# Two waits on SyncE between the context loads and the loads of the later weights

## The edit

Behind the issues of the two context loads SyncE waits until both have landed. The 16 other loads are issued after that, in the same order as before. The matmuls keep their own waits.

```diff
                 load(sp, k.ctx[:], tokens(d["ctx"]), k.ctx_loaded)
                 load(sp, k.ctxT[:], tokens(d["ctxT"]), k.ctxT_loaded)
+                sp.wait_ge(k.ctx_loaded, 16)
+                sp.wait_ge(k.ctxT_loaded, 16)
                 load(sp, k.router[:], d["router"].rearrange("k p e -> p k e"), k.router_loaded)
                 load(sp, k.rscale[:], d["rscale"], k.rscale_loaded)
                 load(sp, k.escale[:], d["escale"].broadcast_to([P, E0]), k.escale_loaded)
```

## What the kernel has to compute

```python
x = x + _L0_attn_ref(_layernorm(x), ...)          # gated delta rule, 16 heads
x = x + _L0_xattn_ref(_layernorm(x), ctx, ctx)
x = x + _L0_ffn_ref(_layernorm(x), ...)           # 8 experts, top 2
...                                               # second layer: the same three parts

def _L0_xattn_ref(q, k, v):
    scaled = jnp.einsum('bsd,bse->bde', q, k) * scale
    attn = jax.nn.softmax(scaled, axis=1)
    return jnp.einsum('bde,bse->bsd', attn, v)
```

## Where the time went without the edit

| | |
|---|---|
| median of 3 runs | 1921.51 us (1921.26 to 1928.65) |
| profiled execution, its own time | 1919.34 us |
| its span | 1917.6 us |
| granted TensorE clock, mean | 0.861 of full speed |
| TensorE matmul busy | 1605.6 us (84%) |
| VectorE busy | 1212.2 us (63%) |
| ScalarE busy | 650.2 us (34%) |
| HBM read | 69.50 MB |

### Its profile

The page is one execution under the profiler, slowest core; times in us unless marked ns, Lnnn a source line. Parts: engine busy times, 40 slices in busy tenths (PEclk is TensorE's granted clock), DMA queues, the critical chain, the costliest instruction groups (busy, mean ns, idle before and its releaser), DMA issues. The chain is left out here.

```text
span 1917.6 us, 28997 instructions
## 1 busy us (share of the span) xinstructions
PE 1605.6 (84%) x10600; PEld 1184.6 (62%) x10600; DVE 1212.2 (63%) x2168; ACT 650.2 (34%) x1140; POOL 401.3 (21%) x598
## 2 busy tenths in 40 slices
PE   4997999799899898897997999926999658566887
PEld 3675677676677577676776777825555447244543
DVE  2665876875776786677669667434232463777884
ACT  1553454344344334343432444302111122334440
POOL 0161250801702503405306100000000011002220
PEclk7997899789888888888987998867999867687999
DMA  1343314013023012112121120052000000000000
GB/s 54 118 111 116 74 54 106 1 63 97 1 84 75 27 58 75 52 33 75 53 77 30 53 80 1 7 188 103 0 1 1 5 14 1 1 1 0 1 1 22
DMA packets 107335, 91.74 MB, mean 48 GB/s; under 512 B 86024, under 2 KB 92560, under 8 KB 104144
## 3 DMA queue, kind: packets, MB, share of 16 engines
q1 hardware_dynamic: 107216, 89.99, 15.9%
HBM read 69.50 MB, written 20.47 MB: 47 GB/s over the span
## 5 line engine op out<-in xcount | busy, mean ns | idle before, releaser
L1573 PE MATMUL ps<-xT,wf 128*128 128x512 f32 x640 | 302.7, 606 | 20.2 <-DVE hd_qT L1140 7.5
L1573 PEld LDWEIGHTS ps<-xT,wf 128*128 128x128 f32 x640 | 116.1, 195 | 135.0 <-issue 103.2
L1943 DVE SCALAR_TENSOR_TENSOR hd_bp<-ps,w,hd_E 128x512 f32<-128x512 f32 (+1 forms) x256 | 137.6, 609 | 71.9 <-PE ps L1617 56.6
L1140 DVE SCALAR_TENSOR_TENSOR hd_vT<-ps,wf,hd_vT 128x510 f32<-128x510 f32 (+2 forms) x192 | 140.1, 743 | 8.3 <-ACT hd_vT L1817 3.7
L1654 PE MATMUL ps<-hd_wo,hd_gT 128*128 128x256 f32 x512 | 133.5, 408 | 2.3 <-DVE x L2013 2.3
L1238 POOL TENSOR_TENSOR h_inv_inv<-h_inv_inv,h_inv_prod 128x31 f32<-128x31 f32 (+15 forms) x217 | 124.7, 575 | 17.1 <-POOL h_inv_prod L1235 0.2
L1218 POOL TENSOR_TENSOR h_inv_low<-h_inv_c 128x992 f32<-128x992 f32 x7 | 13.0, 1853 | 524.1 <-DMA h_inv_b<-brow_d 524.1
L1654 PEld LDWEIGHTS ps<-hd_wo,hd_gT 128*128 128x128 f32 x512 | 102.3, 206 | 29.6 <-issue 13.4
L272 PE MATMUL ps<-xT,gate 128*128 128x512 f32 x256 | 114.0, 599 | 6.1 <-PEq L161 6.1
L1235 POOL TENSOR_TENSOR h_inv_prod<-h_inv_low,h_inv_inv 128x31 f32<-128x31 f32 (+15 forms) x217 | 110.0, 507 | 17.5
L65 POOL TENSOR_SCALAR ln_vare<-ln_mv 128x8 f32<-128x8 f32 x6 | 1.5, 242 | 535.2 <-DVE ln_mv L56 535.2
(11 more groups left out here) (287 smaller groups left out, 3580.0 us busy)
## 6 DMA issues: line engine op xcount, KB each, us to landing
hd_cbc<-crow_d SPq DMA_DIRECT2D x16, 1024.0 KB, 5.9
wf<-in_wf SPq DMA_DIRECT2D x16, 646.0 KB, 4.0
kT_d<-ks_kc SPq DMA_DIRECT2D x16, 512.0 KB, 3.2
hd_kT<-kT_d SPq DMA_DIRECT2D x16, 512.0 KB, 8.1
hd_Z<-invT_d SPq DMA_DIRECT2D x64, 64.0 KB, 4.0
hd_wo<-in_wo SPq DMA_DIRECT2D x16, 256.0 KB, 4.2
gate<-in_gate SPq DMA_DIRECT2D x1, 4096.0 KB, 14.8
h_inv_gram<-gram_d SPq DMA_DIRECT2D x28, 128.0 KB, 6.6
```

Of the source, the lines that this page charges most:

```text
L1140: done(n, nc.vector.scalar_tensor_tensor(out=acc[:, :, back:T], in0=raw[:, :, 0:T - back], scalar=taps[:, TAPS - 1 - back:TAPS - back], in ...
L1573: last = nc.tensor.matmul(k.ps[:, g, :], wf[e][:, at:at + P], k.xT[:, c, g * BANK:(g + 1) * BANK], start=c == 0, stop=c == KT - 1)
L1943: last = nc.vector.scalar_tensor_tensor(out=out[:, b, v], in0=k.ps[:, bank + c, 0:2 * n].rearrange("p (n t) -> p n t", n=2), scalar=col(k. ...
```

## On the chip

Run time stayed within half a per cent, up by 0.49%.

The changed kernel takes 1928.35 us (median of 22 runs, 1916.47 to 1935.73), the kernel before 1920.24 us in the same comparison (22 runs, 1911.73 to 1928.65). The ratio is 1.0049, with a 95% interval of 1.0034 to 1.0065: slower by 9.4 us, 6.5 to 12.5 (the two medians themselves lie 8.1 us apart). The two profiled executions lie further apart, 1917.6 and 1933.6 us of span: that of the changed kernel, 1935.27 us long, is the second slowest of its 22 runs.

A forecast was written before the change was run, and what follows sets the result against it. The prediction took the end of SyncE's list of load issues to hold the layer norm's block and so the matmuls. A slip of about 5 us gave 1921.5 + 5 = 1926.5 us, range 1920.5 to 1931.5.

The forecast's parts named there:

- the end of the list sets the start of the matmuls: Layer 0's cross attention: score matmuls start at 1293.74 us, half a microsecond after SyncE's last of 18 loads, not at ctx's landing.
- the list slips by about 5 us: SyncE's load list: its end follows the stream of transfers, which slips by about 5 us, not the router issue's 7.9.
- the 5.0 us of the sum: Transfer pause after ctxT lands: gate issued 3.46 us after the router, plus an estimated 1.5 us until bytes move.
- the long issues of the list stay: SyncE's list: part of its 22.65 us is stalls behind queued transfers, such as rw's 5.80 us against gate's 0.46.
- The strongest way to a faster kernel: After the wait: empty queue, no stalls, 16 issues of about 0.5 us end near 1288; 1916.5 us, faster by over 0.5%: 0.04.
- the stream slips by about 5 us, and so does everything behind the barrier: From the layer norm's block end on: everything later shifts by the same 5 us, with nothing repaid later.
- within 0.5%: Whole kernel: time stays within 0.5% of the kernel before, chance 0.87; slower by over 0.5% got 0.09.

## Afterwards

### Why the prediction was right in direction and mechanism, and small in size

**The main cause.** The change is slower because the two waits let SyncE finish its list of 18 loads 5.8 us later (5.0 in a second trace), and the end of that list, not the landing of the context, ends the block of the layer norm and so lets the first matmuls of the cross attention start. Up to the next layer norm that costs 4.6 and 4.2 us in the two traces. The rest of the 9.4 us lies behind it: in these traces TensorE had a lower granted clock in stages whose instructions did not change, 9.2 us longer in the one and 2.6 in the other.

**That the end of the list sets the start of the matmuls: shown.** The prediction read it from the half microsecond between the last issue and the first matmul. With the 16 later loads issued in the next block instead, the matmuls began 8.4 us after the layer norm's start in place of 24.2, and the kernel took 13.8 us less. With the list untouched and a wait for the last large load behind it, they began at 38.3 us and the kernel took 13.2 us more, though no load had moved.

**That the list slips by about 5 us: right, by way of two errors that cancel.** The prediction put the wait's end at ctxT's landing; the router's issue came 8.2 us later relative to the layer norm's start, where 7.9 was said. It had gate, the 4 MB load of the experts, go out 3.46 us behind the router, as before; it took 1.87 us, mostly because issuing the router's load took 0.37 us in place of 1.67. Gate's issue slipped by 6.6 us in place of 8.0. Against that, the pause of the transfers was longer than the 5.0 us of the sum, whose 1.5 us from gate's issue until bytes move stood on no row: two slices of 1.75 us at 8 GB/s and a slow one on either side, and gate landed 6.3 us later (25.6 us behind the layer norm's start in place of 19.3). The list's end came out 5.8 us later, the matmuls' start 5.8 and 5.0 in two traces, and the next layer norm 4.6 and 4.2, because the 32 score matmuls took 8.8 and 9.1 us in place of 9.95. That the list's end follows the transfers fits every trace, though no run tested it alone: in all eleven the list ended 3.8 to 4.8 us after gate had landed.

**That the long issues of the list stay: right; why they are long: not shown.** The strongest way to a faster kernel was that an empty queue would let 16 issues of half a microsecond pass, the list ending "near 1288" (the sum gives 1278.5 + 8 = 1286.5). Issuing wo (512 KB) took 4.82 us and rw (2 MB) 5.80, exactly as before. The prediction called them stalls behind queued transfers. It isn't the load's own size or shape, since the load called `we`, of the same size and shape as rw, took 0.47 us; but that the queue is what holds them no run shows. The list came out 2.5 us shorter (20.2 against 22.65), mostly in the first issue and the gap behind it.

**The step that failed: "the stream slips by about 5 us, and so does everything behind the barrier".** The stretch from this layer norm to the next grew by 4.2 and 4.6 us, near the 5 that the sum said, but what lies behind does not move as a rigid block. In the changed kernel's two traces the stages from the second layer norm to the store took 608.3 and 601.8 us against 599.15 and 599.12 in two traces of the kernel before. TensorE ran the same 2,256 matmuls there for 11.4 us longer in the first of them, at a granted clock of 0.93 against 0.95 in the router and the experts and 0.89 against 0.90 at the end, while VectorE's and ScalarE's busy times agreed. 4.6 + 9.2 and 4.2 + 2.6 us stand beside the 9.4 us (6.5 to 12.5) of the comparison; the stages ahead add -0.4 to 2.2 us in these traces, with nothing changed in them.

**What this loss depends on: in part shown.** It isn't the moved loads. A wait that delayed the matmuls by only 2 us with the list unmoved cost 12.1 us (8.1 to 15.9), with 608.56 us from the second layer norm on; a kernel with 16 loads moved and the same idle time of TensorE before the score matmuls, 28.69 us, took 608.57, stage by stage the same to 0.01 us. Nor is it the size of the delay or the idle time as such: idle times of 30.9 and 40.9 us gave 598.8 and 598.9, while 29.3 gave 598.5 and 31.8 gave 601.8.

What sorts the traces is how soon the clock rose within the score matmuls. In the kernel before, the granted clock was 0.50, the 1.2 GHz level, for their first 4 us and 0.58 in the next 2; in the changed kernel it was 0.50 for 2 us, 0.67 in the next 2 and 1.00, the 2.4 GHz level, from there. So these 32 matmuls took 9.95 us in the one and 8.79 in the other. In five traces with 9.3 us or more for them the stages behind took 598.5 to 599.2 us, in five with 8.5 to 9.1 us 601.8 to 608.6 (the kernel with the loads issued one block later is left out: 9.3 and 600.4). An early rise there went with a late one behind the second layer norm: between 24 and 28 us after its start, where the experts' matmuls begin, the granted clock was 0.66 to 0.74 in the first five and 0.50 in the other five. In the router just ahead of that, the same 32 matmuls took 5.67 us in the kernel before and 7.00 in the changed one (mean granted clock 0.65 and 0.50 in a slice of 10 us). This order was found in the finished traces, and no run was made to test it. The Trainium skill, in "TensorE: Matmul & The Clock Gate", section "What's actually happening", says that an activity monitor sets the engine's clock by how busy it has been lately and that its window does not restart with the kernel, so that the point at which the clock rises shifts with where the first matmul falls. The traces agree with the shift: the same 32 score matmuls took 8.5 to 9.95 us, in no order by the idle time. What sets the moment of the rise, and by what chain it reaches the last stage, no run here shows. Nor does one trace speak for a kernel: with a wait that lengthened the layer norm and cross attention by 2.0 us the traced execution lost nothing behind, and the median of seven was 9.4 us more (5.2 to 13.4); with one that lengthened them by 3.8 us the whole kernel came out the same as before (1.0 us more, -2.5 to 4.6).

**The range.** 1920.5 to 1931.5 us held the 1928.35 because it was wider than the sum's own error. The chance for "within 0.5%" was put at 0.87, but the ratio of 1.0049 lies on that edge: with clock losses of up to 9 us behind the cross attention it should have been near a half.

### What to carry to other kernels

Where a block ends only when every engine is through, the length of a list of DMA issues is work on the critical path, also on an engine that computes nothing: ask of every list which block holds it, and put it into one that is long enough. Issuing the 16 loads one block later gave 13.8 us, where waiting for the landings first cost 9.4; even so the cross attention's block ended with the list, and a longer block was not tried. And a shift of a few microseconds between two bursts of matmuls is not paid at its own size: take the stages behind it, with TensorE's busy time and granted clock, from more than one trace before a difference of half a per cent is put down to the edit.

### What was not expected of the hardware

- Issuing a load can take longer than a small load needs to land: rw (2 MB) held the issuing queue for 5.80 us and wo (512 KB) for 4.82, in every trace but one (6.29 for rw), where the router's 8 KB landed 1.9 us after their issue in the changed kernel. Gate (4 MB) took 0.43 to 0.46 us, with transfers ahead of it or without, and `we`, of rw's size and shape, 0.47 or 0.48. The Trainium skill, in "DMA: Bandwidth & Descriptors", section "Issuing engines are not separate DMA queues", calls the time to start a DMA usually small relative to the DMA itself; here it was not small for these two (rw landed 17.2 us after its issue began in the kernel before), and the list of 16 took 20 to 23 us.
- Later stages repeat to a hundredth of a microsecond, or differ by several. The kernels with a wait for ctx alone and with a wait for wqkv behind the list, both with 28.69 us of idle time and 8.97 us of score matmuls, agreed in four later stages to 0.01 us, and two traces of the kernel before (26.75 and 26.87; 9.95 and 9.89) to 0.03; the last stage took 203.8 us in seven of eleven traces, and 205.6 or 208.0 in the others.
- A delay of 2 us cost 12 (8.1 to 15.9), and one of 3.8 us nothing that could be measured (1.0, -2.5 to 4.6), with the same program otherwise.
